# A gated attention block and a routed feed-forward block: where the inner token tiles stand beside the up matrix, and where the down matrix's first routing is made

## Chip, cores and metric

The kernel runs on one core of a Trainium2 chip. The metric is the device time in microseconds of one execution, lower is better. TensorE, VectorE, ScalarE and GpSimd (POOL) work side by side, SyncE (SP) issues transfers, and semaphores order them.

## What is computed

```python
# x: [4096, 256]; E = 8 experts, the best 2 per token; H = 256, I = 1024
def _moe_linear(x, router_w, expert_w):
    logits = x @ router_w.T
    vals, idx = jax.lax.top_k(logits, K)
    probs = jax.nn.softmax(vals, axis=-1)
    onehot = jax.nn.one_hot(idx, n_exp, dtype=x.dtype)
    combine = jnp.einsum('tk,tke->te', probs, onehot)
    for e in range(n_exp):
        out = out + combine[:, e:e + 1] * (x @ expert_w[e].T)
    return out

x = x + attn(layernorm(x), ...)                   # gated attention with groups of 64
xt = layernorm(x)
g = _moe_linear(xt, router_gate, w_gate)          # 256 -> 1024
u = _moe_linear(xt, router_up, w_up)              # 256 -> 1024
inter = jax.nn.silu(g) * u
x = x + _moe_linear(inter, router_down, w_down)   # 1024 -> 256
```

Each of the three matrices has its own router. The down matrix's router reads `inter`, so its choice of experts is known for a token only when that token's inner row is done.

## The kernel before

The attention part runs first and fills the first 346 us, its last steps the time beside the first slots. Then come three routed matrices: gate, up and down. For each of them the 8192 pairs of token and expert are sorted by expert into `NT` = 71 **slots** of 128 rows, the most that two halves of the tokens can need. A slot has one expert. Slots are numbered through the three matrices as `g` (`UP.base` is 71, `DOWN.base` 142), `s` is the number within the matrix.

A slot of gate or up goes like this. POOL gathers its 128 input rows of 1 KB (`gather_rows`, L619), three slots ahead. TensorE transposes them (`turn`, L1044, 2 instructions), ScalarE copies the result (`turned`, L769), TensorE multiplies by the expert's weights (`product`, L1069, 8 instructions of 128x512 in four groups), and the 128 x 1024 result goes to SBUF: one half by ScalarE (L789), the other by VectorE (L1620), and from there to `sorted_d` in DRAM (L796, 512 KB). In the slots of `WHOLE_UP` ScalarE copies both halves (L789, L791) and VectorE is free. A slot of down reads rows of 4 KB (L613), has 8 transposes, the same matmul work, and a scatter of 1 KB rows (L636).

Beside the slots stand the **inner tiles**, `t` = 0 to 31, each of 128 tokens in their first order. For one, POOL gathers four times 128 rows of 4 KB (`gather_products`, L630: both experts' gate rows and both experts' up rows, into one of two buffers `in4[t % 2]`, free again when tile t - 2 is done). ScalarE scales the first ones (L802, L803), VectorE adds the second ones (L1667, L1670), ScalarE takes the silu (L805) and VectorE multiplies (L1677, signal `c_done`). TensorE transposes the tile amid the slot's product (`turn_inner`, L1080, 8 instructions), ScalarE copies (L812), TensorE computes the 8 router logits (`inner_logits`, L1087), and VectorE takes them and picks the best two (`inner_top`, L1682 and behind). SyncE stores the tile to `inter_d` (`store_inter`, L490, 512 KB). In each slot VectorE's program has the elementwise work of the next slot's tile first, then the copy of this slot's half, then the logits of this slot's tile; the transposes of the next tile wait for the logits' copy (`c_lg`) and for `c_done`.

Which slot has which tile is a table: `INNER_UP` for tiles 0 to 15, beside up, and `INNER_DOWN` for tiles 16 to 31, beside down from slot 1 on. Tiles 0 to 15 need only the first 39 slots of up (`FIRST`), tiles 16 to 31 need all 71: `products_stored` makes POOL wait for the last store of them ahead of their gathers.

When tiles 0 to 15 are done, the **first routing of down** (`DOWN_A`) can be made: VectorE marks who goes where (`occupancy`), TensorE sums (`ranks`, L983 and L984), VectorE works out places (`take_ranks`, `places`, `experts`) and makes four batches of one-hot rows (`one_hots`), TensorE adds each to a table (`open_table`, `add_to_table`, L990 and L997), and VectorE turns it into indices (`close_table`, signal `routed`). POOL gathers down's rows only after that, and in its program these gathers stand ahead of those for tiles 16 and 17.

SyncE issues in one order: the stores of tiles 0 to 15, then the loads of down's eight experts (`load_as_freed`, L452, 1 MB each, each after the up products of the expert whose place it takes, and one waited for before the next), then the stores of tiles 16 to 31.

Of the kernel before, what the change touches and what calls it, by code (L numbers as in the profile page):

```python
# [51 lines left out]
HT = T // 2  # L52
NT = 2 * T + E - 1
# [4 lines left out]
BATCHES = HT // B  # L58
# [31 lines left out]
GATE_A, GATE_B, UP_A, UP_B, DOWN_A, DOWN_B = ROUTINGS  # L90
# [1 line left out]
OUT_SLOTS = 4  # L92


INNER_UP = {42 + 3 * t // 2: t for t in range(HT)}
INNER_DOWN = {1 + t: HT + t for t in range(HT)}
OUT_AT = {46 + t: t for t in range(HT)}

WHOLE_UP, WHOLE_DOWN = range(65, NT), range(18, 26)


def halved(g):
# [60 lines left out]
def block_kernel(nc, x_in, ln_g, ln_b, w_h, bh_value, bh_gate, w_qk, b_qk, os_gamma, os_beta, rel_emb, w_out,  # L163
                 b_out, r_gate, w_gate, r_up, w_up, r_down, w_down, bucket_in, out):
    with ExitStack() as ctx:
# [363 lines left out]
        def _(pool):  # L529
# [130 lines left out]
            for s in range(NT):  # L660
                if s + AHEAD < NT:
                    gather_rows(UP.base + s + AHEAD)
                if s == FIRST + 1:
                    products_stored(UP.base + FIRST - 1)
                    for t in range(2):
                        gather_products(t)
                if s in INNER_UP and INNER_UP[s] + 2 < HT:
                    gather_products(INNER_UP[s] + 2)

# [190 lines left out]
        def _(pe):  # L860
# [132 lines left out]
            def add_to_table(k, b, at, first):  # L993
                pe.wait_ge(onehot_ready.sem, k.batch(b) + 1)
                w = 2 * k.width
                for j in range(2 * B):
                    ins = pe.matmul(bank[at][:, first:first + w], one_hots_of[k].row[b % 2][:, j, :],  # L997
                                    one_hots_of[k].tile[b % 2][:, j * w:(j + 1) * w], start=False, stop=False,
                                    skip_group_check=True)
                ins.then_inc(table_mm.sem, 1)  # L1000
# [134 lines left out]
            for s in range(NT):  # L1135
                g = UP.base + s
                if s + 1 < NT:
                    turn(g + 1)
                beside(g, INNER_UP, 1)
                if s == 66:  # L1140
                    ranks(DOWN_A, 1, 0)
                if s == 69:
                    open_table(DOWN_A, 3, 0)
                    add_to_table(DOWN_A, 0, 3, 0)
            for b in range(1, BATCHES):
                add_to_table(DOWN_A, b, 3, 0)

            pe.wait_ge(routed.sem, DOWN_A.n + 1)
            turn(DOWN.base)
# [19 lines left out]
        def _(dve):  # L1169
# [241 lines left out]
            def each_tile(a, groups):  # L1411
                return a[:, 0:groups * HT].rearrange("p (e t) -> p e t", t=HT)
# [4 lines left out]
            def occupancy(k):  # L1417

                r, o = k.route, oh[k.n % 2]
                for c in range(2):  # L1420
                    ins = dve.tensor_tensor(
                        each_tile(o[:, c * WORDS_E:(c + 1) * WORDS_E], E),
                        iota[:, 0:E].unsqueeze(2).to_broadcast([P, E, HT]),
                        top_i[:, r.column, c, k.tokens].unsqueeze(1).to_broadcast([P, E, HT]), ALU.is_equal)
                then(ins)
                dve.tensor_tensor(occ[k.n % 2][:, :], o[:, 0:WORDS_E], o[:, WORDS_E:2 * WORDS_E], ALU.add)\
                    .then_inc(occ_ready.sem, 1)

            def take_ranks(k, at, first):
                dve.wait_ge(rank_mm.sem, k.n + 1)  # L1430
                then(dve.tensor_copy(ranks_in[:, :], bank[at][:, first:first + 2 * WORDS_E]))
# [65 lines left out]
            def experts(k):  # L1497

                r = k.route
                n, w, lo = (SURE, E, 0) if k.part == 0 else (NT - SURE, 3 * E, SURE)  # L1500
                ends = one_hots_of[k].ends
                table = ends[:, 0:n * w].rearrange("p (i e) -> p i e", e=w)
                then(dve.tensor_tensor(table, ends_e[r][0:1, 0:w].unsqueeze(1).to_broadcast([1, n, w]),
                                       slot_rows[:, lo:lo + n].unsqueeze(2).to_broadcast([1, n, w]), ALU.is_le))
                then(dve.tensor_reduce(ex_f[:, 0:n], table, AX.X, ALU.add))
                if k.part == 0:
                    then(dve.tensor_copy(expert_of[r][:, 0:n], ex_f[:, 0:n]))
                    return

                then(dve.tensor_scalar(ex_i[:, 0:n], ex_f[:, 0:n], float(3 * E - 1), None, ALU.min))  # L1510
                then(dve.tensor_scalar(expert_of[r][:, lo:lo + n], ex_i[:, 0:n], E - 1, None, ALU.bitwise_and))
                if r in run_counts:
                    counts = run_counts[r]
                    dve.memset(counts[:, E - 1:E], r.base + NT)
                    then(dve.tensor_scalar(count_f[:, :], ends_e[r][0:1, 2 * E:3 * E], 1.0 / P, float(r.base), ALU.mult,
                                           ALU.add))
                    then(dve.tensor_copy(counts[:, 0:E - 1], count_f[:, 0:E - 1]))

            def one_hots(k, b):

                n = k.batch(b)
                if n >= 2:
                    dve.wait_ge(table_mm.sem, n - 2 + 1)
                t, w = k.part * HT + b * B, k.width

                def spread(a, width):
                    return a[:, t:t + B, :].rearrange("p t k -> p (t k)").unsqueeze(2).to_broadcast([P, 2 * B, width])

                row_oh = one_hots_of[k].row[b % 2]
                parts = one_hots_of[k].tile[b % 2][:, 0:4 * B * w].rearrange("p (t c i) -> p t c i", c=2, i=w)  # L1530
                of_part, of_start = parts[:, :, 0, :], parts[:, :, 1, :]
                dve.tensor_tensor(of_start, iota_h[:, k.lo:k.hi].unsqueeze(1).to_broadcast([P, 2 * B, w]),
                                  spread(pa_h, w), ALU.is_equal).then_inc(dve_step.sem, 1)
                dve.tensor_tensor(row_oh, iota_h[:, :].unsqueeze(1).to_broadcast([P, 2 * B, P]), spread(pb_h, P),
                                  ALU.is_equal)
                dve.wait_ge(dve_step.sem, step.next())
                if k.route is DOWN:

                    both = parts.rearrange("p (t k) c i -> p t k c i", k=2)
                    for c in range(2):  # L1540
                        ins = dve.tensor_scalar(both[:, :, c, 0, :], both[:, :, c, 1, :], slot_part[:, c:c + 1], None,
                                                ALU.mult)
                    then(ins)
                    dve.tensor_tensor(of_start, of_start, spread(slot_start, w), ALU.mult)\
                        .then_inc(onehot_ready.sem, 1)
                    return
                dve.tensor_scalar(of_part, of_start, part[:, :], None, ALU.mult)
                dve.tensor_tensor(of_start, of_start, spread(start_h, w), ALU.mult).then_inc(onehot_ready.sem, 1)

            def close_table(k, at, first):  # L1550
                r, w = k.route, k.width
                dve.wait_ge(table_mm.sem, k.batch(BATCHES - 1) + 1)
                then(dve.tensor_copy(id_f[:, 0:w], bank[at][:, first:first + w]))
                into = kept_f[r] if k.part == 0 else id_f
                then(dve.tensor_tensor(into[:, 0:w], id_f[:, 0:w], bank[at][:, first + w:first + 2 * w], ALU.add))
                lo, n = (0, SURE) if k.part == 0 else (SURE, NT - SURE)
                if k.part == 1:

                    then(dve.tensor_tensor(id_f[:, 0:FIRST - SURE], id_f[:, 0:FIRST - SURE], kept_f[r][:, SURE:FIRST],
                                           ALU.add))  # L1560
                if r is not DOWN:
                    dve.tensor_copy(ids[r][:, lo:lo + n], into[:, 0:n]).then_inc(routed.sem, 1)
                    return

                at = slice(lo, lo + n)
                dve.tensor_scalar(id_i[:, 0:n], into[:, 0:n], -1.0, 0.0, ALU.add, ALU.max)
                then(dve.tensor_scalar(is_spare[:, 0:n], into[:, 0:n], 0.0, None, ALU.is_equal))
                then(dve.tensor_tensor(is_spare[:, 0:n], is_spare[:, 0:n], spare[:, at], ALU.mult))
                then(dve.tensor_scalar(ids[r][:, at], id_i[:, 0:n], 1, None, ALU.logical_shift_right))
                dve.tensor_tensor(slots[:, at], into[:, 0:n], is_spare[:, 0:n], ALU.add).then_inc(routed.sem, 1)  # L1570
# [117 lines left out]
            for s in range(NT):  # L1688
# [3 lines left out]
                    copied(UP.base + s)  # L1692
                if s in INNER_UP:
                    inner_top(INNER_UP[s], 1)
            occupancy(DOWN_A)
            take_ranks(DOWN_A, 1, 0)
            places(DOWN_A)
            for b in range(BATCHES):
                one_hots(DOWN_A, b)
                if b == 1:  # L1700
                    experts(DOWN_A)
            close_table(DOWN_A, 3, 0)

            def turned(g):

# [90 lines left out]
```

## Time and profile before

| | |
|---|---|
| time, median of 3 runs | 1388.41 us (1387.96 to 1391.33) |
| profiled execution: its own time / its span | 1396.59 us / 1394.8 us |
| TensorE busy, matmul | 1265.1 us (91%) |
| VectorE, ScalarE, POOL busy | 609.6 us (44%), 450.4 us (32%), 471.7 us (34%) |
| DMA | 306.49 MB, mean 220 GB/s |

Busy times are sums over the whole span, and the stages of this kernel differ: slots alone, slots with tiles, and the passage from up to down. A row of a timeline gives the start, the time that the merged instructions take, engine, line, operation and tiles, the count, and in brackets how long the engine idled before and what ended that. Times in the rows are from the start of the span. Up's slot 42 begins at about 785 us, its slot 70 ends at about 964.

### The profile page before, as it was taken

The numbers are of one execution on the slowest core, as the hardware profiler recorded it, in microseconds if no ns is written. First come the engines' busy times: TensorE is split into PE (matmuls) and PEld (weight loads), VectorE is DVE, ScalarE is ACT, GpSimd is POOL, SyncE is SP. The second block draws the span as 40 slices with busy tenths as digits, with TensorE's granted clock in tenths as the row PEclk, the third lists the DMA queues.
The fourth block names the chain that finished last, engine by engine and source line by source line (L and its number), as shares of the span: only waits on it lengthen the run. The fifth ranks groups of instructions, "written<-read, shape, count | busy, mean of one in ns | idle before, by whom it ended". The sixth has DMA issues, their size and how long they took to land.

```text
span 1394.8 us, 18626 instructions
## 1 busy us (share of the span) xinstructions
PE 1265.1 (91%) x5412; PEld 822.0 (59%) x5412; DVE 609.6 (44%) x1595; ACT 450.4 (32%) x767; POOL 471.7 (34%) x459
## 2 busy tenths in 40 slices
PE   4999999995999999999999799997788889999993
PEld 2445557884444444444444355553678778888882
DVE  5445335779465731111111265555456562112323
ACT  2343321110222232222222355552455532222322
POOL 2000012322222222222222455641677633444440
PEclk9999999997999999999999899998899999999997
DMA  6222364423744457676555799998999954575545
GB/s 214 91 90 90 130 248 165 151 91 113 267 150 151 167 201 241 211 269 207 185 174 188 249 387 369 391 346 298 401 379 382 357 186 119 155 266 177 185 154 196
DMA packets 93010, 306.49 MB, mean 220 GB/s; under 512 B 13536, under 2 KB 26720, under 8 KB 85760
## 3 DMA queue, kind: packets, MB, share of 16 engines
q0 software_dynamic: 38880, 132.28, 27.0%
q1 hardware_dynamic: 27680, 93.02, 18.5%
q10 hardware_dynamic: 26368, 80.12, 15.9%
q8 instruction: 49, 0.80, 0.2%
q14 instruction: 33, 0.27, 0.1%
HBM read 179.68 MB, written 125.70 MB: 219 GB/s over the span
## 4 chain that ended last, share of the span: by engine, by line
PE 65%; DMA 10%; DVE 9%; issue 6%; POOL 6%; ACT 3%; ACTq 0%; DVEq 0%; POOLq 0%; SPq 0%
PE bank L1069 39%; DMA arena<-sorted,pos_up 8%; PE bank L1044 5%; PE bank L959 4%; POOL arena L630 4%; PE bank L893 4%; PE bank L887 3%; PE bank L915 2%; PE bank L948 2%; PE bank L945 2%; DVE arena L1667 1%; ACT arena L802 1%; PE bank L881 1%; POOL y_d L636 1%; PE bank L868 1%
## 5 line engine op out<-in xcount | busy, mean ns | idle before, releaser
L1069 PE MATMUL bank<-arena 128*128 x2272 | 790.2, 494 | 8.6 <-ACT arena L769 6.1
L1069 PEld LDWEIGHTS bank<-arena 128*128 128x128 f32 x2272 | 420.6, 194 | 238.5 <-issue 211.7
L619 POOL DMA_INDIRECT arena<-x_d,ids x142 | 139.9, 986 | 343.0 <-PE bank L1044 323.6
L1620 DVE COPY arena<-bank 128x512 f32<-128x512 f32 x136 | 93.8, 691 | 302.8 <-PE bank L1069 252.1
L789 ACT ACTIVATE arena<-bank 128x512 f32<-128x512 f32 x142 | 84.5, 595 | 253.9 <-PE bank L1069 220.7
L769 ACT ACTIVATE arena<-bank 128x256 f32<-128x256 f32 (+1 forms) x213 | 96.8, 455 | 192.0 <-DVE arena L1620 106.4
L1044 PEld LDWEIGHTS bank<-ident,arena 128*128 128x128 f32 x852 | 107.4, 147 | 76.0 <-issue 66.6
L1044 PE MATMUL bank<-ident,arena 128*128 128x128 f32 x852 | 132.4, 279 | 16.0 <-DMA arena<-x_d,ids 9.2
L636 POOL DMA_INDIRECT y_d<-arena,slots x71 | 75.5, 1064 | 140.9 <-ACT arena L784 137.5
L1708 DVE COPY arena<-bank 128x512 f32<-128x512 f32 x63 | 43.6, 692 | 156.9 <-PE bank L1044 156.2
L613 POOL DMA_INDIRECT arena<-inter_d,ids x71 | 70.3, 989 | 57.8 <-DVE slots L1570 36.8
L1667 DVE SCALAR_TENSOR_TENSOR arena<-arena,comb_gate 128x1024 f32<-128x1024 f32 x32 | 41.1, 1285 | 99.8 <-ACT arena L802 99.8
L630 POOL DMA_INDIRECT arena<-sorted,pos_gate x64 | 60.3, 943 | 60.4 <-DVE arena L1677 39.3
L1080 PE MATMUL bank<-ident,arena 128*128 128x128 f32 x256 | 37.8, 296 | 43.7 <-DVE lg L1682 27.4
L630 POOL DMA_INDIRECT arena<-sorted,pos_up x64 | 68.5, 1070 | 19.5 <-issue 19.5
L784 ACT ACTIVATE arena<-bank 128x256 f32<-128x256 f32 x71 | 27.0, 381 | 144.6 <-PE bank L1069 144.6
L1087 PEld LDWEIGHTS bank<-rd_sb,arena 128*128 128x128 f32 x512 | 62.4, 192 | 9.1 <-ACT arena L812 5.8
L1080 PEld LDWEIGHTS bank<-ident,arena 128*128 128x128 f32 x256 | 30.6, 151 | 62.7 <-DVE arena L1677 62.3
L959 PE MATMUL bank<-arena 128*128 128x256 f32 x256 | 58.9, 390 | 6.1 <-DVE arena L1314 6.1
L893 PE MATMUL bank<-arena 128*128 128x512 f32 x128 | 58.2, 608 | 2.6 <-DVE arena L1272 2.6
L584 POOL TENSOR_SCALAR arena<-arena,gamma_col,beta_col 128x512 f32<-128x512 f32 x8 | 10.2, 1278 | 145.1 <-ACT arena L724 145.1
L1087 PE MATMUL bank<-rd_sb,arena 128*128 128x8 f32 x512 | 59.2, 251 | 0.0
(218 smaller groups left out, 1221.0 us busy)
## 6 DMA issues: line engine op xcount, KB each, us to landing
sorted<-arena ACTq DMA_DIRECT2D x142, 512.0 KB, 3.0
inter_d<-arena SPq DMA_DIRECT2D x32, 512.0 KB, 6.5
gate_d<-arena SPq DMA_DIRECT2D x8, 1024.0 KB, 3.8
v_d<-arena SPq DMA_DIRECT2D x8, 1024.0 KB, 3.8
arena<-gate_d SPq DMA_DIRECT2D x8, 1024.0 KB, 4.8
arena<-v_d SPq DMA_DIRECT2D x8, 1024.0 KB, 6.8
arena<-in_w_gate SPq DMA_DIRECT2D x8, 1024.0 KB, 5.9
arena<-in_w_up SPq DMA_DIRECT2D x8, 1024.0 KB, 6.0
```

The source lines that it names most:

```text
L613: pool.indirect_dma_start(rows_down[b], None, inter_d[0:known, :], indexed(ids[r][:, s:s + 1]))\
L619: pool.indirect_dma_start(rows_in[b], None, x2_d[0:known, :], indexed(ids[r][:, s:s + 1]))\
L630: pool.indirect_dma_start(in4[t % 2][k], None, sorted_d[r][0:known[r], :], indexed(at)).then_inc(c_got[t % 2].sem, 16)
L636: pool.indirect_dma_start(y_d[:, :], indexed(slots[:, s:s + 1]), y_down[s % OUT_SLOTS], None)\
L769: ins = act.activation(rows_t[g % 2][:, 0:w], bank[2 * (g % 2)][:, 0:w], ACT.Copy)
L789: ins = act.activation(y_s[g % 2][:, 0:512], bank[4 + 2 * (g % 2)][:, :], ACT.Copy)
L893: ins = pe.matmul(bank[5 + s % 2][:, :], nt_s[b][:, k, s * P:(s + 1) * P], wh_sb[:, k, 0:HID], start=(k == 0), stop=(k == KD - 1))
L959: ins = pe.matmul(bank[4 + h][:, (s % 2) * D:(s % 2 + 1) * D], gated[c][:, s * P:(s + 1) * P], wo_sb[:, c, :], start=(c == 0), stop=(c == ...
L1044: ins = pe.transpose(bank[2 * (g % 2) + k // 4][:, (k % 4) * P:(k % 4 + 1) * P], rows[:, k * P:(k + 1) * P], ident[:, :])
L1069: ins = pe.matmul(bank[4 + 2 * (g % 2) + h][:, 0:w], rows_t[g % 2][:, k * P:(k + 1) * P], w_sb[:, ds(e * SLAB + (k * width + h * w), w)], ...
L1087: ins = pe.matmul(bank[first][:, 0:E], inter_t[:, k * P:(k + 1) * P], rd_sb[:, k, :], start=(k == 0), stop=(k == KI - 1))
L1620: dve.tensor_copy(y_s[g % 2][:, 512:1024], bank[5 + 2 * (g % 2)][:, :]).then_inc(out_half.sem, 1)
```

## The change

The sixteen inner tiles of up stand at slots 42, 43, 45, 46, 48, ..., 63, 64 before, two in three slots. Now they stand at slots 42 to 57, one in each. The first routing of down was begun by TensorE and VectorE behind the last tile: ranks beside slot 66, the table's first batch beside slot 69, its other three behind slot 70. Now the ranks stand beside slot 58, the table is opened beside slot 61, and its four batches are added beside slots 62 to 65; VectorE does its part at slot 58. The slots whose output ScalarE copies whole are 58 to 65 in place of 65 to 70.

```diff
-INNER_UP = {42 + 3 * t // 2: t for t in range(HT)}
+INNER_UP = {42 + t: t for t in range(HT)}
...
-WHOLE_UP, WHOLE_DOWN = range(65, NT), range(18, 26)
+WHOLE_UP, WHOLE_DOWN = range(58, 66), range(18, 26)
...
                 beside(g, INNER_UP, 1)
-                if s == 66:
+                if s == 58:
                     ranks(DOWN_A, 1, 0)
-                if s == 69:
+                if s == 61:
                     open_table(DOWN_A, 3, 0)
-                    add_to_table(DOWN_A, 0, 3, 0)
-            for b in range(1, BATCHES):
-                add_to_table(DOWN_A, b, 3, 0)
+                if s in range(62, 62 + BATCHES):
+                    add_to_table(DOWN_A, s - 62, 3, 0)
...
                 if s in INNER_UP:
                     inner_top(INNER_UP[s], 1)
-            occupancy(DOWN_A)
-            take_ranks(DOWN_A, 1, 0)
-            places(DOWN_A)
-            for b in range(BATCHES):
-                one_hots(DOWN_A, b)
-                if b == 1:
-                    experts(DOWN_A)
-            close_table(DOWN_A, 3, 0)
+                if s == max(INNER_UP):
+                    occupancy(DOWN_A)
+                if s == 58:
+                    take_ranks(DOWN_A, 1, 0)
+                    places(DOWN_A)
+                    for b in range(BATCHES):
+                        one_hots(DOWN_A, b)
+                        if b == 1:
+                            experts(DOWN_A)
+                    close_table(DOWN_A, 3, 0)
```

How the instructions move, at three places. First POOL's gathers from the third tile's on, before (L619 is a slot's input rows, L630 a tile's products):

```order
L630 DMA arena<-sorted,pos_gate 128x1024 x2
L630 DMA arena<-sorted,pos_up 128x1024 x2
L619 DMA arena<-x_d,ids 128x256
L630 DMA arena<-sorted,pos_gate 128x1024 x2
L630 DMA arena<-sorted,pos_up 128x1024 x2
L619 DMA arena<-x_d,ids 128x256 x2
L630 DMA arena<-sorted,pos_gate 128x1024 x2
L630 DMA arena<-sorted,pos_up 128x1024 x2
```

and now:

```order
L630 DMA arena<-sorted,pos_gate 128x1024 x2
L630 DMA arena<-sorted,pos_up 128x1024 x2
L619 DMA arena<-x_d,ids 128x256
L630 DMA arena<-sorted,pos_gate 128x1024 x2
L630 DMA arena<-sorted,pos_up 128x1024 x2
L619 DMA arena<-x_d,ids 128x256
```

Each tile's four gathers now have one slot's gather between them, where one and two took turns. Twelve slots' gathers in place of six follow the last tile's.

Then TensorE at the end of up, before (L1069 is the last product, L997 the table, L1044 down's first transposes):

```order
L1069 ISA
L1069 MATMUL bank<-arena 128x512
L997 MATMUL bank<-arena 128x78 x24
L1044 MATMUL bank<-ident,arena 128x128 x16
L1051 TENSOR_LOAD expert_of
```

and, now, one of the four batches, between the products of two slots:

```order
L1069 ISA
L1069 MATMUL bank<-arena 128x512
L997 MATMUL bank<-arena 128x78 x8
L1044 MATMUL bank<-ident,arena 128x128 x2
L1051 TENSOR_LOAD expert_of
```

The 24 table matmuls that stood between the last product and down are among the slots now, with the batch that stood ahead of slot 70's product.

Last VectorE at the end of the routing, before (L1708 is `turned` for down):

```order
L1566 TENSOR_SCALAR id_i<-kept_f 128x25
L1567 TENSOR_SCALAR is_spare<-kept_f 128x25
L1568 TENSOR_TENSOR is_spare<-is_spare,spare 128x25
L1569 TENSOR_SCALAR ids<-id_i 128x25
L1570 TENSOR_TENSOR slots<-kept_f,is_spare 128x25
L1708 COPY arena<-bank 128x512 x2
```

and now (line numbers of the changed file, one lower or higher; L1619 is the copy of a slot's half):

```order
L1566 TENSOR_SCALAR is_spare<-kept_f 128x25
L1567 TENSOR_TENSOR is_spare<-is_spare,spare 128x25
L1568 TENSOR_SCALAR ids<-id_i 128x25
L1569 TENSOR_TENSOR slots<-kept_f,is_spare 128x25
L1619 COPY arena<-bank 128x512 x5
L1709 COPY arena<-bank 128x512 x2
```

Between the end of the routing and down stand the copies of slots 66 to 70 now, five of them.

## Rows read from the trace of the kernel before

**Rows 1.** windows of three stages; after each engine busy us (instructions), PEclk, DMA share, GB/s
```profile
806.00:918.60 112.60, 103.95 (x469) 61.67 (x468) 65.00 (x127) 67.02 (x96) 65.72 (x67) 0.97 1.01 381
...
968.00:991.00 23.00, 9.98 (x48) 8.93 (x48) 6.18 (x13) 5.20 (x7) 13.05 (x14) 0.73 0.97 369
1009.80:1099.60 89.80, 74.02 (x481) 66.65 (x481) 51.27 (x101) 51.01 (x70) 64.59 (x60) 0.95 1.00 381
```

**Rows 2.** timeline of TensorE, slots without tiles: start us, us, line
```profile
778.34 3.60 PE L1069 MATMUL bank<-arena 128*128 x8
...
782.00 3.60 PE L1069 MATMUL bank<-arena 128*128 x8
```

**Rows 3.** timeline of TensorE, slots with tiles, the tiles' transposes
```profile
797.12 1.97 PE L1080 MATMUL bank<-ident,arena 128*128 128x128 f32 x8 [9.59 <-DVE arena L1677]
...
805.84 1.06 PE L1080 MATMUL bank<-ident,arena 128*128 128x128 f32 x8 [0.26 <-DVE lg L1682]
...
815.94 1.09 PE L1080 MATMUL bank<-ident,arena 128*128 128x128 f32 x8
...
824.24 1.07 PE L1080 MATMUL bank<-ident,arena 128*128 128x128 f32 x8 [1.81 <-DVE lg L1682]
...
928.99 1.09 PE L1080 MATMUL bank<-ident,arena 128*128 128x128 f32 x8 [0.21 <-DVE arena L1677]
...
937.05 1.07 PE L1080 MATMUL bank<-ident,arena 128*128 128x128 f32 x8 [1.57 <-DVE lg L1682]
```

**Rows 4.** timeline of VectorE between two tiles
```profile
819.68 1.28 DVE L1667 SCALAR_TENSOR_TENSOR arena<-arena,comb_gate 128x1024 f32<-128x1024 f32 x1 [3.19 <-ACT arena L802]
...
823.94 0.16 DVE L1682 COPY lg<-bank 128x8 f32<-128x8 f32 x1
```

**Rows 5.** timeline of TensorE, end of up and start of down
```profile
964.30 1.02 PE L997 MATMUL bank<-arena 128*128 128x78 bf16 x16
967.34 0.47 PE L997 MATMUL bank<-arena 128*128 128x78 bf16 x8 [2.02 <-DVE arena L1544]
974.60 3.65 PE L1044 MATMUL bank<-ident,arena 128*128 128x128 f32 x16 [6.79 <-issue]
...
991.02 1.97 PE L1080 MATMUL bank<-ident,arena 128*128 128x128 f32 x8 [6.44 <-DVE arena L1677]
```

**Rows 6.** chain of waits at the two restarts: start us, us, what
```profile
771.20 3.45 PE bank L1069 x8
...
778.83 0.94 POOL arena L630
...
791.18 1.15 ACT arena L802
...
973.24 0.93 POOL arena L630
...
986.04 1.16 ACT arena L802
```

**Rows 7.** timeline of TensorE, down's tiles in every slot, transposes
```profile
1009.77 1.06 PE L1080 MATMUL bank<-ident,arena 128*128 128x128 f32 x8 [2.34 <-DVE lg L1682]
...
1020.20 1.94 PE L1080 MATMUL bank<-ident,arena 128*128 128x128 f32 x8 [3.30 <-DVE lg L1682]
...
1099.57 1.94 PE L1080 MATMUL bank<-ident,arena 128*128 128x128 f32 x8 [4.15 <-DVE lg L1682]
```

**Rows 8.** timeline of VectorE, the routing of down's first half
```profile
949.82 0.42 DVE L1438 TENSOR_TENSOR_SCAN incl<-keep,ranks_in 128x128 f32<-128x128 f32 x1
...
969.04 0.19 DVE L1570 TENSOR_TENSOR slots<-kept_f,is_spare 128x25 int32<-128x25 f32 x1
```

**Rows 9.** timeline of SyncE; DMA of its queue from 968 to 991: packets, MB, share
```profile
937.56 55.68 SPq L452 DMA_DIRECT2D arena<-in_w_down  x8
1000.98 8.92 SPq L490 DMA_DIRECT2D inter_d<-arena  x3
...
q1 hardware_dynamic: 418, 3.15, 35.9%
```

## The prediction, made before the changed kernel was run

> **What bounds the kernel now.** I read the busy time by stage first, then TensorE in order of time through the tiles and across the end of the up matrix, then what VectorE does between two tiles, then the two restarts of the tile pipeline, and last SyncE's queue.
>
> From slot 42 to slot 64 of the up matrix the sixteen inner token tiles are made. The windows show the DMA engines full in that stage (share 1.01, 381 GB/s) and TensorE busy for only 103.95 of 112.60 us; the same full DMA at the same 381 GB/s stands where the down matrix has a tile in every slot [rows 1]. Without a tile a slot is pure TensorE work: the starts of two slots' products are 782.00 − 778.34 = 3.66 us apart [rows 2]. With tiles, each tile's eight transposes (L1080) mark the pace [rows 3]. Two consecutive slots with tiles are 8.30 us apart (815.94 to 824.24), the shortest 8.06 (928.99 to 937.05); over an empty slot it is 10.10 (805.84 to 815.94), all of it TensorE's own work, without a gap. So a slot with a tile is 10.10 − 3.66 = 6.44 us of TensorE work, and between neighbouring tiles TensorE waits 1.6 us or more. It waits for VectorE: the products of gathered rows start at 819.68, and the copy of the logits that frees the next transposes starts at 823.94, in VectorE's own order behind them [rows 4]. The sixteen tiles take 937.05 − 797.12 = 139.93 us, 9.33 us a tile, empty slots between them included.
>
> Behind them come six slots without tiles, to about 966. Right behind slot 70's product TensorE adds two batches to the routing's table, at 964.30, and after a wait the last one at 967.34. It idles 6.79 us, and does two turns and one and a half products of down. Then it waits 6.44 us for the first down tile, whose transposes start at 991.02 [rows 5]. I call 964.30, the end of up's products, the mark E. From E to 991.02 are 26.7 us. POOL could not ask for that tile's rows before 973.24, as it stood behind the third matrix's routing, and ScalarE had the rows at 986.04 [rows 6].
>
> **The change, part by part.** Only differences count; I add them up against the profiled execution (1396.59 us; span 1394.8), and apply the sum to the median of the runs, 1388.41, which lies 8.2 us or 0.6% lower.
>
> *Tiles in every slot, 42 to 57.* Fifteen intervals at a pace p replace 139.93 us. No row shows that pace in up. From below it is held by the chain through VectorE: 8.06 us [rows 3]. From above it is held by the 9.33 us a tile of now, as a slot's row traffic less for each pair can't slow it. Between them stands the DMA. A slot with a tile moves four gathers of 128 rows of 4 KB (2.10 MB), the sorted store (0.52), the store of the tile (0.52) and a gather of input rows (0.13): 3.28 MB, and at 381 GB/s [rows 1] 8.6 us. The nearest row, down's stage with a tile in every slot and the same 3.28 MB (an inner gather in place of the sorted store), makes ten tiles from 1009.77 to 1099.57: 8.98 us each [rows 7]. I take 8.8, between these two: 15 × 8.8 = 132.0 us, so **−7.9**. At 8.06 it is −19.0, at 9.33 nothing.
> The Trainium skill, "DMA: Bandwidth & Descriptors", Specifications, gives a fabric ceiling of 435 GB/s and some 358 GB/s from HBM for one core. By the first the 3.28 MB would be an estimated 7.5 us, below the chain, and the pace 8.06 (rival 1); by the second an estimated 9.2 us (rival 2). The measured 381 lies between, in reads and writes together, and the sum goes by it.
>
> *The seven empty slots between the tiles.* They move behind the tiles: 13 slots follow the last tile in place of six. There each costs its full 3.66 us, where now it filled a wait: 7 × 3.66 = **+25.6**. This is the price of the change. For each such slot an interval of 10.10 becomes one of 8.8 plus 3.66.
>
> *The routing of down's first half.* VectorE's part runs from 949.82 to 969.04, 19.4 us with its last row [rows 8], and overlaps only partly now. It moves to slots 58 to 65, 8 × 3.66 = 29 us, in which ScalarE copies both halves of the output, as it does beside slots 65 to 70 now; those ran at the same pace. The first one in need of VectorE again is slot 66's copy; 10 us of cover is left, and I cost the move at nothing. Without that cover its 19.4 us would come back. The tables of three batches, now behind E, come ahead of it, 8 matmuls of 0.47 us together for each [rows 5]: **+1.4** ahead of E.
>
> *E to the first down tile.* With ids ready early, POOL gathers down's first rows beside the last up slots. What is left is: last product stored, then products gathered. The trace shows this twice over. At the first tile: product of slot 38 starting at 771.20 ends at 774.65, POOL's first gather 778.83, so 4.2 us; from it to ScalarE's first read 12.35 us (to 791.18). At the down restart the same wait was 12.80 us (973.24 to 986.04), and from there to the transposes 4.98 us [rows 5, 6]. Together 4.2 + 12.4 + 5.0 = 21.6, and with some w_down traffic in the way of the store 21.8 us in place of 26.7: **−4.9**. TensorE's work in it, 9.98 us before and at the low clock in part [rows 1], is hidden in the wait; what is late next is the gather itself.
>
> *The w_down loads.* SyncE starts them only after all sixteen tiles are stored (937.56) and is at them for 55.68 us, to 993.24; the store of the first down tile is queued behind them and goes out at 1000.98 [rows 9]. They will start some 26 us earlier relative to down, beside thirteen light slots. Between 968 and 991 they still put 3.15 MB of weights beside the restart's gathers [rows 9]. From below the gain is nothing, from above the DMA time of that, 3.15 MB at 381 GB/s = 8.3 us. The first three down intervals, 991.02 to 1020.20, exceed three of 8.98 by 2.2 us [rows 5, 7]; nearest to that I take **−1.5**.
>
> Sum: −7.9 + 25.6 + 1.4 − 4.9 − 1.5 = **+12.7 us**, so 1388.4 + 12.7 = 1401.1.
>
> **The rivals.** 0.3% of the median, 4.2 us, is about what a measurement of this kernel tells from no change.
> 1. *The chain sets the pace, not the DMA.* p = 8.06, 11.1 us less than forecast: +1.6, 1390.0 us. For it: the 8.30 and 8.06 intervals at a full DMA. Against: those have an empty slot at either side, in which the queues catch up, and down never holds that pace.
> 2. *Gather latency keeps the pace of now.* Two input buffers per tile, each refilled only when its tile is done; if the wait for the rows does not shrink, p stays near 9.3: +12.7 + 7.9, 1409.0 us. For it: ScalarE now and then waits for the rows already. Against: each pair of tiles has 0.66 MB less in the way, 1.7 us at 381 GB/s.
> 3. *Faster.* The w_down loads are what fills the DMA at down's start; once they are gone from it the full 8.3 us come back, in down's first tiles, and the tiles of up go at 8.06. Then 12.7 − 11.1 − 6.8 = −5.2, 1383.2 us. It decides only with p under 8.13, as the sum must go below −4.2. Against: the stage after 1009.8 has no weights to load and is full all the same [rows 1].
> 4. *The change doesn't hide the routing*: VectorE, short of a table that TensorE adds only one slot at a time, ends late and holds slot 66. It would have to be 10 us late before anyone waited, and each us more adds one: 1406.1 at 15. Nothing speaks for it.
>
> **How the numbers follow.** Forecast (p 8.5 to 9.1, +8 to +17): 0.62. Rival 1 with p under 8.3: 0.13. Rival 2: 0.19. Rival 3: 0.05. Rival 4: 0.01, its end slower. The range goes from rival 1 to rival 2: 1389 to 1409. It leaves out rival 3 and a restart that costs more. Faster 0.05; same 0.13; slower 0.82.
>
> **What would show it.** The transposes of L1080 in slots 42 to 57 about 8.8 us apart, the DMA share 1.0 there; thirteen slots of 3.66 us behind them; E about 19.1 us later than now; no wait for a routing between; about 21.8 us from E to down's first transposes, with POOL waiting for the last store; TensorE's granted clock below full in that gap, as it is now (0.73 between 968 and 991 [rows 1]); all w_down loads but the last landed before E. It is wrong if tiles come at 8.1 us or below, if the gathers at the restart land within 9 us, or if down's stage runs at under 8.6 us a tile.

## The result, and the profile after

The changed kernel took 1405.97 us (median of 4, 1401.86 to 1408.0) beside 1389.87 for the one before (median of 4, 1387.96 to 1395.65); the ratio of the runs is 1.0102, with a 95% interval of 1.0075 to 1.013. Run again beside later experiments it was 1.0086 (1.0058 to 1.0113). By these two ratios it is slower by 14 and by 12 us (the medians above lie 16.1 us apart); forecast were 12.7. The profiled execution's span is 1402.5 us.

I read both traces from the same mark on, the transposes of tile 0, since the time ahead of it differs by some us from run to run with nothing changed there (797.12 before, 790.7 to 800.0 in the traces below). TensorE's timeline of the changed kernel: start us, us, line.

```profile
792.59 1.97 PE L1080 MATMUL bank<-ident,arena 128*128 128x128 f32 x8 [9.41 <-DVE arena L1676]
...
818.33 1.06 PE L1080 MATMUL bank<-ident,arena 128*128 128x128 f32 x8 [1.51 <-DVE lg L1681]
...
826.64 1.06 PE L1080 MATMUL bank<-ident,arena 128*128 128x128 f32 x8 [1.86 <-DVE lg L1681]
...
921.13 1.06 PE L1080 MATMUL bank<-ident,arena 128*128 128x128 f32 x8 [1.12 <-DVE lg L1681]
...
925.71 3.60 PE L1069 MATMUL bank<-arena 128*128 x8
...
969.58 3.60 PE L1069 MATMUL bank<-arena 128*128 x8
974.41 3.70 PE L1069 MATMUL bank<-arena 128*128 x8 [1.23 <-ACT arena L769]
977.94 1.91 PE L1044 MATMUL bank<-ident,arena 128*128 128x128 f32 x16
982.53 5.40 PE L1069 MATMUL bank<-arena 128*128 x16 [2.68 <-ACT arena L769]
...
1001.62 1.97 PE L1080 MATMUL bank<-ident,arena 128*128 128x128 f32 x8 [11.08 <-DVE arena L1676]
...
1132.65 1.09 PE L1080 MATMUL bank<-ident,arena 128*128 128x128 f32 x8 [2.38 <-DVE lg L1681]
```

The tiles now come one behind the other, and from 792.59 to 921.13 are 128.54 us, 8.57 a tile. All but one of the fifteen behind tile 0 still wait for VectorE's copy of logits. Slot 58's product, the first behind the tiles, starts at 925.71, slot 70's at 974.41; 977.94 is the mark E. From there to the first down tile are 23.68 us, 11.08 of them an idle wait at its end. The last tile of down is at 1132.65. In the kernel before it is here:

```profile
1125.24 1.06 PE L1080 MATMUL bank<-ident,arena 128*128 128x128 f32 x8 [1.74 <-DVE lg L1682]
```

The stages next to each other, each the difference of two starts (E before is 964.30 [rows 5]; end is the end of the span):

| us | before | changed | difference | forecast |
|---|---|---|---|---|
| tile 0 to tile 15 | 139.93 | 128.54 | −11.4 | −7.9 |
| tile 15 to E | 27.25 | 56.81 | +29.6 | +27.0 |
| E to tile 16 | 26.72 | 23.68 | −3.0 | −4.9 |
| tile 16 to tile 31 | 134.22 | 131.03 | −3.2 | −1.5 |
| tile 31 to end | 269.56 | 269.85 | +0.3 | 0 |
| sum | 597.68 | 609.91 | **+12.2** | **+12.7** |

The windows of the changed kernel, which answer to [rows 1] (busy us of PE, PEld, DVE, ACT and POOL, granted clock, DMA share, GB/s):

```profile
801.30:921.10 119.80, 95.21 (x476) 61.98 (x476) 70.72 (x140) 72.39 (x98) 67.43 (x68) 0.96 0.97 373
921.10:957.00 35.90, 35.87 (x148) 19.00 (x149) 20.27 (x66) 12.25 (x25) 9.79 (x8) 1.00 0.87 278
957.00:978.00 21.00, 18.94 (x55) 8.37 (x52) 3.98 (x11) 5.18 (x11) 2.83 (x3) 1.00 0.89 325
978.00:1001.60 23.60, 9.86 (x49) 8.06 (x47) 5.63 (x7) 5.68 (x8) 10.59 (x11) 0.76 0.82 295
```

The stage of the tiles has its DMA at 0.97 and 373 GB/s. What is new is the second and third line: 13 slots with only a sorted store and a row gather each, and still a DMA at 0.87 and 0.89, with TensorE at 18.94 of 21.00 us at their end. In the fourth the granted clock averages 0.76, as the idle wait before has 0.73 [rows 1]. SyncE's queue says what fills it (timeline of SyncE):

```profile
921.65 60.05 SPq L452 DMA_DIRECT2D arena<-in_w_down  x8
1001.59 25.96 SPq L490 DMA_DIRECT2D inter_d<-arena  x4
```

The loads of down's weights start with the last tile. The eighth is issued at 981.4, at the end of that row, and lands 7.4 us later, at 988.8: 10.8 us behind E. The chain of waits then shows what they do to the passage:

```profile
974.73 6.90 DMA sorted<-arena
...
987.43 0.94 POOL arena L630
...
996.64 1.16 ACT arena L802
```

The store of slot 69 takes 6.90 us. The same kind of store let POOL go at tile 0's restart; there, in the kernel before, the chain has it as

```profile
775.45 2.61 DMA sorted<-arena
```

A slot's result goes into one of two buffers, so it can be copied only when the store of two slots earlier has landed. Slot 70's copy waits for slot 68's store, which was issued at 973.37 and took 7.0 us (timeline of ScalarE):

```profile
980.48 0.60 ACT L789 ACTIVATE arena<-bank 128x512 f32<-128x512 f32 x1 [5.78 <-DMA sorted<-arena]
981.26 0.37 ACTq L796 DMA_DIRECT2D sorted<-arena  x1
```

It waits 5.78 us at 980.48, with slot 70's product done since 977.94. So the last store is issued at 981.26, 3.3 us behind E; it lands 5.4 us later, and POOL starts its first gather at 987.43, E + 9.5 us. The same wait stands ahead of E too: the product of slot 70 starts 974.41 − 969.58 = 4.83 us after the one before it, in place of 3.66, 1.23 of them idle for a copy of ScalarE's.

### The profile page after: what moved, and what is told of

Read it like the earlier page. It is cut to its first block, busy times and chain, and to the rows that moved or that the text cites. A ratio compares the mean times of both kernels' runs of the same rounds, so it can differ in the third digit from the quotient of the medians.

```text
span 1402.5 us, 18625 instructions
## 1 busy us (share of the span) xinstructions
PE 1260.3 (90%) x5412; PEld 820.0 (58%) x5412; DVE 608.0 (43%) x1593; ACT 452.0 (32%) x769; POOL 472.9 (34%) x459
## 4 chain that ended last, share of the span: by engine, by line
PE 65%; DMA 12%; DVE 10%; POOL 5%; issue 4%; ACT 4%; ACTq 0%; DVEq 0%; POOLq 0%; SPq 0%
PE bank L1069 39%; DMA arena<-sorted,pos_up 7%; PE bank L1044 5%; PE bank L893 4%; POOL arena L630 4%; PE bank L959 4%; PE bank L887 3%; DMA sorted<-arena 3%; PE bank L915 2%; PE bank L948 2%; PE bank L945 2%; DVE arena L1666 2%; ACT arena L802 1%; PE bank L881 1%; POOL y_d L636 1%
## 5 line engine op out<-in xcount | busy, mean ns | idle before, releaser
L1069 PE MATMUL bank<-arena 128*128 x2272 | 788.2, 493 | 11.1 <-ACT arena L769 9.3
L1069 PEld LDWEIGHTS bank<-arena 128*128 128x128 f32 x2272 | 419.9, 194 | 240.2 <-issue 213.5
L619 POOL DMA_INDIRECT arena<-x_d,ids x142 | 144.3, 1017 | 359.9 <-PE bank L1044 342.3
L1619 DVE COPY arena<-bank 128x512 f32<-128x512 f32 x134 | 92.4, 691 | 306.3 <-PE bank L1069 252.8
L1044 PEld LDWEIGHTS bank<-ident,arena 128*128 128x128 f32 x852 | 104.9, 145 | 65.7 <-issue 57.6
L1044 PE MATMUL bank<-ident,arena 128*128 128x128 f32 x852 | 129.9, 275 | 8.0 <-DMA arena<-x_d,ids 8.0
L630 POOL DMA_INDIRECT arena<-sorted,pos_gate x64 | 60.3, 942 | 80.9 <-issue 39.7
L630 POOL DMA_INDIRECT arena<-sorted,pos_up x64 | 64.1, 1002 | 19.5 <-issue 19.5
```

Source lines behind the costliest of these rows:

```text
L619: pool.indirect_dma_start(rows_in[b], None, x2_d[0:known, :], indexed(ids[r][:, s:s + 1]))\
L630: pool.indirect_dma_start(in4[t % 2][k], None, sorted_d[r][0:known[r], :], indexed(at)).then_inc(c_got[t % 2].sem, 16)
L1044: ins = pe.transpose(bank[2 * (g % 2) + k // 4][:, (k % 4) * P:(k % 4 + 1) * P], rows[:, k * P:(k + 1) * P], ident[:, :])
L1069: ins = pe.matmul(bank[4 + 2 * (g % 2) + h][:, 0:w], rows_t[g % 2][:, k * P:(k + 1) * P], w_sb[:, ds(e * SLAB + (k * width + h * w), w)], ...
L1619: dve.tensor_copy(y_s[g % 2][:, 512:1024], bank[5 + 2 * (g % 2)][:, :]).then_inc(out_half.sem, 1)
```

## The experiments

All counted from the same marks; ratios to the kernel before are of the timed runs.

**The table alone, routing left late.** Of the change only

```diff
-INNER_UP = {42 + 3 * t // 2: t for t in range(HT)}
+INNER_UP = {42 + t: t for t in range(HT)}
```

> The kernel before with the tile table of the change alone: a tile in each of slots 42 to 57, the routing of down still from slot 66 on. My theory (the moved slots are the price, the hidden routing gives little back): slots 42 to 57 at 8.6 us a tile as in the changed kernel, 13 slots of 3.66 us behind them, and from the end of up to the first down tile the 26.7 us of before in place of 23.7. So 1.5 to 3 us slower than the changed kernel, 14 to 19 slower than before. Rival (the routing's hiding is worth what it took, 19 us, less a little): at least 8 us slower than the changed kernel.

Measured 1.0073 (1.0057 to 1.009), 1402.01 us: not slower than the changed kernel at all, so neither the theory's 1.5 to 3 us nor the rival's 8 show. The trace: 128.01 us to tile 15, then (timelines of TensorE and of POOL):

```profile
978.13 0.75 PE L997 MATMUL bank<-arena 128*128 128x78 bf16 x16
...
1002.85 1.94 PE L1080 MATMUL bank<-ident,arena 128*128 128x128 f32 x8 [4.27 <-DVE arena L1677]
```
```profile
983.32 0.94 POOL L613 DMA_INDIRECT arena<-inter_d,ids  x1 [27.02 <-DVE slots L1570]
...
987.07 0.94 POOL L630 DMA_INDIRECT arena<-sorted,pos_gate  x1 [0.30 <-issue]
```

From tile 15 (923.08) to tile 16 are 79.77 us here, 80.49 in the changed kernel and 80.36 in its repetition. The dense table makes the whole loss, and hiding the routing is worth nothing that these runs can tell: POOL waits to E + 5.2 for the routing here, gathers three slots' rows, and asks for products at E + 8.9; there it waits to E + 9.5 for the last store.

**Fewer weights in the changed kernel, and in the one before.**

```diff
             def load_expert(e, w):
-                sp.dma_start(w_sb[:, ds(e * SLAB, SLAB)], w[:, ds(e * SLAB, SLAB)]).then_inc(w_landed.sem, 16)
+                n = SLAB // 8 if w is w_down else SLAB
+                sp.dma_start(w_sb[:, ds(e * SLAB, n)], w[:, ds(e * SLAB, n)]).then_inc(w_landed.sem, 16)
```

> The changed kernel with only an eighth of each down expert's weights loaded; the rest of its place keeps up's. Theory (the w_down loads now compete with the sorted stores of the last up slots, which TensorE and then POOL wait for): the 3.4 us that slots 58 to 70 take beyond 13 x 3.66 us vanish, the last store is there 4 to 5 us behind the last product in place of 9.5, and the run is 6 to 9 us faster than the changed kernel. Rival (the restart is gather latency, and the loads' traffic is filler): 0 to 2 us faster.

Seven eighths of down's weights are left out, so up's stay in their place. Measured 1.0046 (1.0027 to 1.0065), some 6 to 8 us less than the changed kernel's two ratios. Timelines of TensorE and POOL:

```profile
922.32 1.80 PE L1081 MATMUL bank<-ident,arena 128*128 128x128 f32 x8 [3.06 <-DVE lg L1682]
...
928.58 3.60 PE L1070 MATMUL bank<-arena 128*128 x8
...
977.77 1.91 PE L1045 MATMUL bank<-ident,arena 128*128 128x128 f32 x16
...
996.88 1.97 PE L1081 MATMUL bank<-ident,arena 128*128 128x128 f32 x8 [10.57 <-DVE arena L1677]
```
```profile
982.25 0.94 POOL L631 DMA_INDIRECT arena<-sorted,pos_gate  x1 [17.26 <-issue]
```

The last three stores of up take 2.6 to 2.7 us each, in place of 5.4 to 7.0. POOL asks at E + 4.48 in place of 9.5, and tile 16 comes at E + 19.11 in place of 23.7. That part of the theory stands. Ahead of E the total hides what happens: tile 15 to E is 55.45 us, hardly less than the 56.81 and 55.60 of the changed kernel's two traces. But from slot 58's product to E (928.58 to 977.77) are 49.19 us, where the changed kernel has 52.23 (925.71 to 977.94) and its repetition 51.03. Here no product waits for a copy; what that saves went at tile 15, which came after 3.06 us of idling, its transposes at 1.80 us instead of 1.06. Two runs with all the weights, e4 and e5 below, have 49.19 too. So the waits for stores cost this stage 3.0 and 1.8 us in the changed kernel's two traces and nothing in others. The routing's own matmuls cost what is left above thirteen slots of 3.65: 1.7 us, with ranks and one batch among them that stood in this stretch before.

> The kernel before with only an eighth of each down expert's weights loaded. Theory (there the loads meet the restart's gathers and the first down tiles): 2 to 5 us faster than before, in the gathers at the restart and the first three down tiles. If the forecast's third rival was right on its price, 8 us or more. If the loads cost nothing here, 0 to 1 us.

Measured 0.9975 (0.996 to 0.999): 3.5 us, as the theory had it; its profiled run is an unusually quick one, so I read only its passage, 23.88 us from E to tile 16 in place of 26.72. The forecast's third rival wanted 8.3 us from the loads; seven eighths of them gave 3.5.

**Both.** The dense table, routing late, few weights.

> The dense tile table alone (down's routing late, as in e1) with an eighth of down's weights (as in e2). Theory (the moved routing is worth something only where the loads don't hold the last stores up): from the end of up to the first down tile 24 to 25 us, against 19.1 in e2, so that the early routing is worth about 5 us here, where it was worth nothing between e1 and the changed kernel. Rival (the early routing is worth nothing anyway): 19 to 20 us here too.

Measured 1.007 (1.0045 to 1.0096), the same as the dense table with all the weights (1.0073): without the early routing, fewer weights are worth nothing that can be told. Timelines of TensorE and POOL:

```profile
979.57 1.01 PE L998 MATMUL bank<-arena 128*128 128x78 bf16 x16
...
1003.23 1.64 PE L1081 MATMUL bank<-ident,arena 128*128 128x128 f32 x8 [3.82 <-DVE arena L1678]
```
```profile
984.76 0.94 POOL L614 DMA_INDIRECT arena<-inter_d,ids  x1 [26.49 <-DVE slots L1571]
...
988.50 0.94 POOL L631 DMA_INDIRECT arena<-sorted,pos_gate  x1 [0.30 <-issue]
```

23.66 us from E to tile 16, a little under the theory's 24, against 19.11 in the run with the early routing. Without the weights' traffic the early routing shortens the passage by 4.6 us, the forecast's 4.9 nearly; with it, by 1.0 (24.72 against 23.68) or nothing (24.76 in the repetition). Not all of the 4.6 is gain, as its matmuls stand ahead of E there: from tile 15 to tile 16 it is 76.49 against 74.56, so 1.9 us.

**What sets the pace between tiles: the store halved, and the copy moved.** First, each of tiles 0 to 15 stores half as much in its slot (the other half of the rows is filled earlier, with input rows).

```diff
-                sp.dma_start(inter_d[t * P:(t + 1) * P, :], inter[t % 2]).then_inc(c_stored[t % 2].sem, 16)
+                w = INNER // 2 if t < HT else INNER
+                sp.dma_start(inter_d[t * P:(t + 1) * P, 0:w], inter[t % 2][:, 0:w]).then_inc(c_stored[t % 2].sem, 16)
```

> The changed kernel, in which each of tiles 0 to 15 stores only its first half beside its slot; the other half of the rows is filled with input rows early in up. 0.26 of 3.28 MB less in each slot with a tile. If the DMA sets the pace of 8.57 us: 0.3 to 0.7 us less for each of the 15 intervals, 5 to 10 us in all. If the chain through VectorE sets it: nothing, within 1.5 us.

Measured 1.0035 (1.0015 to 1.0054), 7 to 9 us less than the changed kernel. The window of its tiles, and TensorE at tiles 0, 1, 2, 3 and 15:

```profile
794.60:919.10 124.50, 98.43 (x510) 64.45 (x511) 75.66 (x146) 77.10 (x105) 74.13 (x73) 0.99 0.96 349
```
```profile
794.65 1.97 PE L1086 MATMUL bank<-ident,arena 128*128 128x128 f32 x8 [9.78 <-DVE arena L1682]
...
803.37 1.06 PE L1086 MATMUL bank<-ident,arena 128*128 128x128 f32 x8 [0.70 <-DVE lg L1687]
...
811.26 1.06 PE L1086 MATMUL bank<-ident,arena 128*128 128x128 f32 x8 [1.43 <-DVE lg L1687]
...
820.00 1.06 PE L1086 MATMUL bank<-ident,arena 128*128 128x128 f32 x8 [2.29 <-DVE lg L1687]
...
919.11 1.06 PE L1086 MATMUL bank<-ident,arena 128*128 128x128 f32 x8 [1.74 <-DVE lg L1687]
```

124.46 us, 8.30 a tile: 3.1 to 4.1 us less for fifteen intervals than in the changed kernel's two traces, not 5 to 10. Six traces with this tile table and whole stores (the changed kernel's two, e1, e2, e6 and g1) lie between 126.71 and 129.28, so 2.2 us of it are outside their spread. The DMA carries 349 GB/s, where the changed kernel has 369 over the same stretch, and six of the fifteen intervals stand at 7.88 or 7.89 (803.37 to 811.26 is one). The changed kernel's two traces have one and four of these, and nothing shorter. So there is a floor near 7.9 us, the chain's. The surplus above it is, in part, waiting for gathered rows: ScalarE waits for them 6.9 and 7.0 us in all between tile 0 and tile 15 in the changed kernel's traces, 4.6 in g1's, the quickest of the six, and 4.2 here. TensorE's granted clock is 0.99 here, too, in place of 0.95 and 0.96; which of that is cause and which consequence no run separates. Behind the tiles it has 53.76 us to E, without a wait for a store, and 126.77 in down's stage, which the edit doesn't touch; that I can't explain.

Second, `WHOLE_UP` begins at 42 in place of 58, so that ScalarE copies both halves.

> The changed kernel, in which ScalarE copies both halves of the output in the slots with tiles too (42 to 65), so that VectorE's copy of 0.6 us is no longer between a tile's last multiply and the logits' copy that frees the next transposes. If that chain sets the pace: up to 0.5 us less an interval, 4 to 8 us in all, unless ScalarE's extra 0.6 us lands in the chain. If the DMA sets it: nothing, within 1.5 us.

Measured 1.0055 (1.0025 to 1.0085). Tile 0 to 15: 126.11 us, 8.41 a tile, against 128.54 and 127.58: 1.5 to 2.4 us less, but only 0.6 less than g1's 126.71, with VectorE's copy in place. So a gain from the copy isn't shown here; if there is one it is under the 4 us of the theory. ScalarE's waits for gathered rows add up to 12.7 us in this trace, against 6.9 and 7.0, so what the copy frees can go into them.

**Between the two tables.** Three tiles in four slots, the routing behind them.

```diff
+INNER_UP = {42 + 4 * t // 3: t for t in range(HT)}
+WHOLE_UP, WHOLE_DOWN = range(63, NT), range(18, 26)
...
+                if s == 63:
                     ranks(DOWN_A, 1, 0)
...
+                if s in range(67, 67 + BATCHES):
+                    add_to_table(DOWN_A, s - 67, 3, 0)
```

> Between the two: tiles in three of four slots, 42 to 62, the routing beside slots 63 to 70. By the same sum: five intervals of 10.1 and ten of 8.5 us, so 5 us less than before for the tiles, two more slots behind them (+7.3), the tables +1.4, and the restart 3 us shorter if the routing ends with slot 70: within 3 us of before, about 12 us faster than the changed kernel. Rival (the spread of the tiles doesn't matter, the change lost its time elsewhere): as slow as the changed kernel.

Measured 1.0065 (1.0036 to 1.0094), 9 us slower than before and, by the ratios, 3 to 5 faster than the changed kernel, which their intervals don't tell apart: missed. 138.02 us for the tiles, where I had summed 135 (the ten intervals between neighbours average 8.75, at a DMA share of 0.97), and no gain from E to tile 16, 26.56 us, as the gathers run beside two expert loads, of 9.1 and 9.4 us (timelines of POOL and ScalarE):

```profile
972.65 0.94 POOL L630 DMA_INDIRECT arena<-sorted,pos_gate  x1 [0.51 <-issue]
```
```profile
988.14 1.15 ACT L802 ACTIVATE arena<-arena,comb_gate 128x1024 f32<-128x1024 f32 x1 [5.72 <-DMA arena<-sorted,pos_up]
```

15.49 us from asking to having, where the changed kernel has 9.21 and the one before 12.80.

**Filling the wait ahead of tile 16.** Tiles 16 to 31 two slots later, in the changed kernel and in the one before, the second routing two slots later too.

```diff
-INNER_DOWN = {1 + t: HT + t for t in range(HT)}
+INNER_DOWN = {3 + t: HT + t for t in range(HT)}
```

> The changed kernel with tiles 16 to 31 beside down's slots 3 to 18 in place of 1 to 16, and down's second routing two slots later. Theory (the 23.7 us between up and the first down tile are a wait for the last store and the gathers, in which TensorE has only 10 us of work): two more slots of down, 4.9 us each, fill it, so 7 to 10 us faster than the changed kernel. Rival (the time moves to the second routing, which is two slots later while slot 25 still waits for it): 0 to 3 us faster.

> The same shift by two slots in the kernel before. There down's rows are asked for only behind the routing, and TensorE idles 6.8 us ahead of down and 6.4 ahead of its first tile; only the second can be filled. Theory: 4 to 7 us faster than before. Rival: 0 to 2 us faster.

Measured 1.0149 (1.0117 to 1.0182) and 1.0071 (1.0044 to 1.0098): both theory and rival fell, the first is some 6 to 9 us slower than the changed kernel, the second 10 us slower than before. TensorE's timeline of the second:

```profile
990.75 1.97 PE L1044 MATMUL bank<-ident,arena 128*128 128x128 f32 x8 [11.25 <-DMA arena<-inter_d,ids]
```
```profile
1173.25 1.94 PE L1044 MATMUL bank<-ident,arena 128*128 128x128 f32 x8 [6.79 <-issue]
```

11.25 us of waiting for the rows of slot 3, which POOL asks for behind the eight gathers of products, and 6.79 us at 1173.25 for the second routing, where there was no wait before. The path from the last tile through the second routing had no slack for two slots.

**A version that might beat both.** The table of before, ScalarE copying both halves from slot 42 on, ranks beside slot 65.

```diff
-WHOLE_UP, WHOLE_DOWN = range(65, NT), range(18, 26)
+WHOLE_UP, WHOLE_DOWN = range(42, NT), range(18, 26)
...
-                if s == 66:
+                if s == 65:
                     ranks(DOWN_A, 1, 0)
-                if s == 69:
+                if s == 68:
                     open_table(DOWN_A, 3, 0)
-                    add_to_table(DOWN_A, 0, 3, 0)
-            for b in range(1, BATCHES):
+                if s in (68, 69):
+                    add_to_table(DOWN_A, s - 68, 3, 0)
+            for b in range(2, BATCHES):
```

> The kernel before with its tiles in two of three slots, the routing's ranks beside slot 65 in place of 66 and its first two table batches beside 68 and 69, and ScalarE copying both halves from slot 42 on. Theory: POOL is let go 2 to 3 us earlier at the end of up, and the eight intervals between neighbouring tiles lose some 0.3 us each: 3 to 6 us faster than before. Rival (the last stores, held up by down's weights, then hold POOL instead, as in the changed kernel): 0 to 2 us faster.

Measured 0.9989 (0.9968 to 1.001): no difference that can be told. POOL's timeline:

```profile
962.73 0.94 POOL L613 DMA_INDIRECT arena<-inter_d,ids  x1 [24.05 <-DVE slots L1571]
...
965.22 0.94 POOL L613 DMA_INDIRECT arena<-inter_d,ids  x1 [0.31 <-issue]
968.23 0.94 POOL L630 DMA_INDIRECT arena<-sorted,pos_gate  x1 [2.07 <-issue]
```

The routing lets POOL go at E + 2.4 in place of E + 5.2, and then it waits 2.07 us for the last store, as the rival had it. But that is not all of it. In this trace tiles 0 to 15 take 136.47 us in place of 139.93 (138.40 and 138.85 in e3 and e7, with the same table), and E to tile 16 takes 24.98 in place of 26.72, so 3 to 5 us are won, as the theory had it, and lost again behind tile 16 (timelines of TensorE, VectorE and SyncE):

```profile
1012.88 1.94 PE L1080 MATMUL bank<-ident,arena 128*128 128x128 f32 x8 [11.83 <-DVE lg L1683]
```
```profile
1011.44 1.23 DVE L1678 TENSOR_TENSOR arena<-arena 128x1024 f32<-128x1024 f32 x1 [9.31 <-DMA inter_d<-arena]
```
```profile
1005.13 7.88 SPq L490 DMA_DIRECT2D inter_d<-arena  x3
```

Tile 17 to tile 18 are 18.93 us, where before has 9.45. Tile 18 is written into the buffer of tile 16, and SyncE stores tile 16 only behind the eighth load, at 1005.13, though its transposes stood at 985.27. In the kernel before the same wait is 0.61 us. So a restart that comes early runs into the loads through SyncE's order as well. This profiled execution is 4.7 us above the median of its kernel, so others may lose less there, and no run moves the stores ahead of the loads. Added to it, down's tiles and second routing one slot later, and slot 3's rows gathered first:

```diff
-INNER_DOWN = {1 + t: HT + t for t in range(HT)}
+INNER_DOWN = {2 + t: HT + t for t in range(HT)}
...
-            for s in range(AHEAD):
+            for s in range(AHEAD + 1):
                 gather_rows(DOWN.base + s)
...
-                if s + AHEAD < NT:
+                if s >= 1 and s + AHEAD < NT:
                     gather_rows(DOWN.base + s + AHEAD)
```

> The same with down's tiles one slot later (2 to 17), its second routing one slot later, and the input rows of down's slot 3 gathered ahead of the first products, so that they don't queue behind eight gathers as in e6 and e7. Theory: the wait ahead of the first down tile holds one more slot of 4.9 us, of which the second routing takes 1 to 3 back: 1 to 4 us faster than h1. Rival (the first tile moves by the slot): same as h1 or up to 3 slower.

Measured 0.9984 (0.9965 to 1.0003): the same as h1, and not told from before either. Its trace has a long interval at the same place, 13.36 us, 1.89 of them VectorE's wait for a tile's store. Last the changed kernel again, on the chip of these:

> The changed kernel once more, on the chip of the next three runs, so that they can be compared with it. 12 to 16 us slower than before; counted from the first tile's transposes to the end of the span 610 us, within 3.

Measured 1.0086 (1.0058 to 1.0113), 606.38 us from tile 0 to the end: three and a half short of the expected 610 (within 3 was the expectation), so a single trace of this kernel carries an uncertainty of that size, as large as most of the five terms. Both versions above beat it by 1%.

## Why the prediction was right, point by point

The sign and the size came out, and the tiles' pace and the price of the moved slots are right as mechanisms. That the sum came out to half a microsecond, 12.2 against 12.7, is luck: the terms missed by −3.5, +2.6, +1.9 and −1.7 us and nearly cancel, and the repetition's trace gives +8.7 against the same trace of before.

*The pace.* Forecast 8.8, measured 8.57 and 8.51, above the chain's floor and close to the 8.6 that the bytes over 381 GB/s gave. e4 shows a floor of 7.9, where I had put it at 8.06, and a surplus that shrinks with the bytes. Down's 8.98 was the wrong neighbour to lean on. The agreement with 8.6 is closer than the arithmetic deserves: from tile 1 to tile 15 the changed kernel's DMA carried 373 GB/s, which makes 3.19 MB of each interval and not 3.28, and 3.28 MB at 373 would be 8.8.

*The moved slots.* Forecast 25.6 + 1.4 = 27.0, measured +29.6 and +28.4. The shift and the tables were right: without a wait for a store (e4, 53.76 us) it is +26.5. What was left out are those waits, 1.8 and 3.0 us. "Each costs its full 3.66 us" took it for granted that the light slots run alone, while the expert loads stand beside them. All loads but the last were to land before E; the seventh landed at 980.2 and the eighth at 988.8, with E at 977.94.

*The passage.* Forecast 21.8 us, measured 23.7 and 24.8. Here two numbers were wrong and in part cancelled. "4.2 us" from the last product to the first gather was 9.5 (10.5 in the repetition), because the eight expert loads, started with the last tile, now ended beside the last slots and held the stores up; and the gathers took 9.2 and 9.3 in place of 12.4, as the last load landed 1.4 us after the first of them was issued. e2 has 4.5, near the forecast's 4.2. The step that failed is to take the store's time from slot 38, which had no loads beside it, and give the loads 0.2 us.

*The routing.* "I cost the move at nothing" held, it delayed nobody. Of the "10 us of cover" under 3 were left, though: VectorE waited for TensorE's batches between slots (5.66 us ahead of the last step), and ended at 958.6, with slot 66's product done at 961.3. But what it was to gain wasn't there: e1 without it is as fast. The last store, held by the loads, and the routing hide behind each other; only with both out of the way (e2, against e1 and g1) does the passage shorten, to 19.1.

*The loads in down's stage.* −1.5 forecast, −3.2 and −3.9 in the traces; e4, with nothing changed there, has 4 us less again, so a difference of this size isn't shown to be the loads'.

The rivals: the first had its 8.06 too high and too steady; of the second the pace didn't stay; the third priced the loads at 8.3 us, and e3 took away seven eighths of them for 3.5 us. The fourth didn't happen. Of the three signs of being wrong none came, two by little: the gathers landed in 9.2 us against 9, and down's tiles came 8.7 us apart against 8.6.

## What to carry to other kernels

A slot of work that sits in a wait is free; moved out, it costs its full length, so before making a pipeline denser count which slots now hide in its waits. When a stage leaves the critical path, look at what starts with its end: here eight loads queued behind the tiles moved along with them and landed beside the last stores. And if two waits end close together, as the routing and the last store do (POOL asked at E + 8.9 for the one, at E + 9.5 and 10.5 for the other), taking one away shows nothing.

## What the hardware showed beside that

The time of a transfer depended on what else was under way: a 512 KB store took 2.61 us in one chain and 6.90 in another beside 1 MB loads; the gathers of a tile's products took 9.2, 12.8 and 15.5 us from the first issue to the first use in three kernels, the longer ones with loads beside them throughout, and 9.7 with an eighth of the weights (e2). A tile stage at a DMA share of 0.97 still went 3 to 4 us quicker when 8% of its bytes were left out.
